# Tail of a vision tower: q, k and v made in two slots of half the tokens each, sixteen attention stages from a chunk's first slot on

## What was changed

TensorE's `project`, ScalarE's copies of q and v and VectorE's `keep_k` become two stages, 3 for the first half of the tokens and 4 for the second; all stages after them have numbers one higher, 16 in all. Stage `p` now stands in slot `p`, from slot 0 on. Stages 0, 1 and 2 are thereby one slot earlier, the first half of the projection too, and the rest stay in the slots they had. `LAG` goes from 3 to 2: `turn_z` and `end_sums` stand in slot 1, `end_root` and `end_tokens` in slot 2. VectorE has the attention stage of a slot ahead of `end_sums` and `end_tokens` instead of behind them. ScalarE's wait for the seven loads of expert weights, at the start of its tail program, now follows the 16 stages of chunk 0. Left out below is the same renumbering of later stages.

```diff
@@ -31,7 +31,7 @@
 
 CHUNKS = TOK // CH
 STEPS, END_STEPS = {"pe": 12, "act": 11, "dve": 50}, 12
-STAGES, LAG = 15, 3
+STAGES, LAG = 16, 2
 PLACE = {"var1": 5, "n1": 7, "k": 8, "sub": 13, "p0": 17, "p": 18, "o": 19, "h2": 20, "var2": 25, "n2_hl": 29,
          "logit": 30, "diff": 35, "g": 50}
 EPS = 1e-5
@@ -915,25 +915,24 @@
                         last = pe.transpose(bank[0:D, 6 + s, cols(t)], tok_n[:, t, :], ident[:, :])
                     last.then_inc(t_pe[s], 1)
 
-            def project(n):
-                for s in range(2):
-                    act_past(s, n, 3)
-                    if s == 0:
-                        if n >= 2:
-                            pe.wait_ge(e_dve[1], (n - 2) * END_STEPS + 2)
-                        else:
-                            act_past(0, n, 1)
+            def project(n, s):
+                act_past(s, n, 3)
+                if s == 0:
+                    if n >= 2:
+                        pe.wait_ge(e_dve[1], (n - 2) * END_STEPS + 2)
                     else:
-                        act_past(0, n, 4)
-                    mm(bank[0:D, 5, :], attn_sb[:, 0:D], xt[:, COLS[s]], start=True, stop=True).then_inc(t_pe[s], 1)
-                    if s == 1:
-                        dve_past(0, n, "k")
-                    mm(bank[0:D, 6, :], attn_sb[:, D:2 * D], xt[:, COLS[s]], start=True, stop=True).then_inc(t_pe[s], 1)
-                    act_past(1 - s, n, (3, 5)[s])
-                    for t in TILES[s]:
-                        last = mm(bank[:, 7, t % HT * 66:(t % HT + 1) * 66], xt[:, tok(t)],
-                                  attn_sb[:, 2 * D:3 * D + 2], start=True, stop=True, skip_group_check=True)
-                    last.then_inc(t_pe[s], 1)
+                        act_past(0, n, 1)
+                else:
+                    act_past(0, n, 4)
+                mm(bank[0:D, 5, :], attn_sb[:, 0:D], xt[:, COLS[s]], start=True, stop=True).then_inc(t_pe[s], 1)
+                if s == 1:
+                    dve_past(0, n, "k")
+                mm(bank[0:D, 6, :], attn_sb[:, D:2 * D], xt[:, COLS[s]], start=True, stop=True).then_inc(t_pe[s], 1)
+                act_past(1 - s, n, (3, 5)[s])
+                for t in TILES[s]:
+                    last = mm(bank[:, 7, t % HT * 66:(t % HT + 1) * 66], xt[:, tok(t)],
+                              attn_sb[:, 2 * D:3 * D + 2], start=True, stop=True, skip_group_check=True)
+                last.then_inc(t_pe[s], 1)
 
             def scores(n):
@@ -1060,23 +1059,23 @@
                     reorder(n)
                 elif at == 2:
                     turn_tokens(n)
-                elif at == 3:
-                    project(n)
-                elif at == 4:
+                elif at in (3, 4):
+                    project(n, at - 3)
+                elif at == 5:
                     scores(n)
-                elif at == 6:
+                elif at == 7:
...
+                elif at == 14:
                     turn_gates(n)
-                elif at == 14:
+                elif at == 15:
                     bias_sums(n)
 
@@ -1097,8 +1096,8 @@
                     down(c, p)
                     if p == LAG - 1 and c >= 1:
                         turn_z(c - 1)
-                    if c + 1 < CHUNKS and p >= 1:
-                        attention_stage(c + 1, p - 1)
+                    if c + 1 < CHUNKS:
+                        attention_stage(c + 1, p)
                     if p + 1 < PAIRS:
                         up(c, 2 * p + 3)
                     elif c + 1 < CHUNKS:
@@ -1107,8 +1106,6 @@
 
         @block.scalar
         def _(act):
-            act.wait_ge(ld_moe, 16 * NMOE)
...
@@ -1139,30 +1136,30 @@
                     root(n, "var1")
                 elif at == 2:
                     copy(n, lambda s: xt[0:D, COLS[s]], lambda s: bank[0:D, 6 + s, :], 2)
-                elif at == 3:
-                    for s in range(2):
-                        act.wait_ge(t_pe[s], n * STEPS["pe"] + 3)
-                        act.activation(q_t[:, COLS[s]], bank[0:D, 5, :], ACT.Copy).then_inc(t_act[s], 1)
-                        act.wait_ge(t_pe[s], n * STEPS["pe"] + 5)
-                        act.activation(flat(v_sb[:, PART[s], :]), bank[:, 7, 0:HT * 66], ACT.Copy).then_inc(t_act[s], 1)
-                elif at == 5:
+                elif at in (3, 4):
+                    s = at - 3
+                    act.wait_ge(t_pe[s], n * STEPS["pe"] + 3)
+                    act.activation(q_t[:, COLS[s]], bank[0:D, 5, :], ACT.Copy).then_inc(t_act[s], 1)
+                    act.wait_ge(t_pe[s], n * STEPS["pe"] + 5)
+                    act.activation(flat(v_sb[:, PART[s], :]), bank[:, 7, 0:HT * 66], ACT.Copy).then_inc(t_act[s], 1)
+                elif at == 6:
                     for s in range(2):
                         act.wait_ge(t_dve[s], n * STEPS["dve"] + PLACE["sub"])
...
@@ -1182,6 +1179,7 @@
 
             for at in range(STAGES):
                 attention_stage(0, at)
+            act.wait_ge(ld_moe, 16 * NMOE)
             rectify(0, 0)
             keep_spread(0, 0)
             rectify(0, 1)
@@ -1284,18 +1282,14 @@
                     settled(s)
                     done(s, dve.tensor_tensor(dst[:, PART[s], :], centred[:, PART[s], :], wide(row(s, 12)), ALU.mult), name)
 
-            def keep_k(n):
-                for s in range(2):
-                    pe_past(s, n, 4)
-                    done(s, dve.tensor_copy(k_t[:, COLS[s]], bank[0:D, 6, :]), "k")
-
-                for s in range(2):
-                    act_past(s, n, 5)
-                    done(s, dve.tensor_scalar(row(s, 5), v_sb[:, PART[s], D], 0.0, None, ALU.not_equal))
-                    done(s, dve.tensor_scalar(row(s, 6), v_sb[:, PART[s], D + 1], 0.0, None, ALU.not_equal))
-                for s in range(2):
-                    settled(s)
-                    done(s, dve.tensor_tensor(row(s, 13), row(s, 5), row(s, 6), ALU.mult))
+            def keep_k(n, s):
+                pe_past(s, n, 4)
+                done(s, dve.tensor_copy(k_t[:, COLS[s]], bank[0:D, 6, :]), "k")
+                act_past(s, n, 5)
+                done(s, dve.tensor_scalar(row(s, 5), v_sb[:, PART[s], D], 0.0, None, ALU.not_equal))
+                done(s, dve.tensor_scalar(row(s, 6), v_sb[:, PART[s], D + 1], 0.0, None, ALU.not_equal))
+                settled(s)
+                done(s, dve.tensor_tensor(row(s, 13), row(s, 5), row(s, 6), ALU.mult))
 
...
@@ -1398,24 +1392,24 @@
                     spreads(n, tok_h, 1)
                 elif at == 1:
                     normed(n, tok_n, 1, "n1")
-                elif at == 3:
-                    keep_k(n)
-                elif at == 4:
+                elif at in (3, 4):
+                    keep_k(n, at - 3)
+                elif at == 5:
                     less_maximum(n)
-                elif at == 5:
...
```

More of the change, by code:

```diff
@@ L1062, in attention_stage @@
                     turn_tokens(n)
-                elif at == 3:
-                    project(n)
-                elif at == 4:
+                elif at in (3, 4):
+                    project(n, at - 3)
+                elif at == 5:
                     scores(n)
-                elif at == 6:
+                elif at == 7:
                     turn_probabilities(n)
-                elif at == 7:
+                elif at == 8:
                     mix_values(n)
-                elif at == 8:
+                elif at == 9:
                     project_out(n)
-                elif at == 10:
+                elif at == 11:
                     turn_normed(n)
-                elif at == 11:
+                elif at == 12:
                     gate_scores(n)
-                elif at == 13:
+                elif at == 14:
                     turn_gates(n)
-                elif at == 14:
+                elif at == 15:
                     bias_sums(n)
@@ L1152, in attention_stage @@
                                        scale=float(D) ** -0.5).then_inc(t_act[s], 1)
-                elif at == 6:
+                elif at == 7:
                     copy(n, lambda s: flat(prob_t[:, PART[s], :]), lambda s: bank[:, (7, 5)[s], :], 7)
-                elif at == 9:
+                elif at == 10:
                     root(n, "var2")
-                elif at == 10:
+                elif at == 11:
                     copy(n, lambda s: x_hl[n % 2][:, COLS[s]], lambda s: bank[:, (7, 5)[s], :], 10)
-                elif at == 12:
+                elif at == 13:
                     for s in range(2):
```

## What the kernel has to compute

```python
h = tok(x)                     # Fourier layers over 64 images of 64x64 pixels, width 32, then fc1, fc2: one value a pixel
                               # a token is one row of 64 values; 64 images x 64 rows = 4096 tokens
n1 = layernorm(h)
q, k, v = n1 @ Wq.T + bq, n1 @ Wk.T + bk, n1 @ Wv.T + bv
row_mask = (q[:, :, 0] != 0) & (k[:, :, 0] != 0)
prob = softmax(where(row_mask, q @ k.T / sqrt(64), -1e9))       # within each image's 64 tokens
h = h + where(row_mask, prob, 0) @ v @ Wo.T + bo
n2 = layernorm(h)
top_w = softmax(top_k(n2 @ gate_w + gate_b, 2))                  # 2 of 16 experts
moe = sum(top_w * (relu(n2 @ w1[e] + b1[e]) @ w2[e] + b2[e]))    # all experts computed, F = 128
y = n2 + moe
out = h + layernorm(y) * gamma + beta
```

## Baseline

| | |
|---|---|
| time, median of 3 | 1820.73 us |
| the profiled execution's own time, and its span | 1813.91 us, 1812.0 us |
| TensorE (PE), weight loads (PEld) | 1633.6 us (90%), 954.7 us (53%) |
| VectorE (DVE), ScalarE (ACT), GpSimd (POOL) | 1076.8, 714.1, 91.2 us |
| 1472 to 1490 us: PE busy, mean granted clock | 3.75 us, 0.54 |
| 1490 to 1548 us (chunk 0's stages): PE busy, clock | 35.54 of 58 us, 0.55 |
| 1548 to 1616 us (chunk 0's slots) | 60.53 of 68 us, 0.95 |
| 1616 to 1686 us (chunk 1's slots) | 60.63 of 70 us, 0.95 |
| 1686 to 1756 us (chunk 2's slots) | 61.02 of 70 us, 0.93 |
| 1756 to 1812 us (chunk 3's slots and the end) | 39.22 of 56 us, 0.87 |
| L1267 and L1271 in chunk 1, two instructions each | 0.75 us and 0.75 us |

### One profiled run, no edit

The page is one execution under the profiler, slowest core; times in us unless marked ns, Lnnn a source line. Parts: engine busy times, 40 slices in busy tenths (PEclk is TensorE's granted clock), DMA queues, the critical chain, the costliest instruction groups (busy, mean ns, idle before and its releaser), DMA issues. The chain is left out here.

```text
span 1812.0 us, 98494 instructions
## 1 busy us (share of the span) xinstructions
PE 1633.6 (90%) x44176; PEld 954.7 (53%) x44176; DVE 1076.8 (59%) x1843; ACT 714.1 (39%) x960; POOL 91.2 (5%) x76
## 2 busy tenths in 40 slices
PE   8889999997899999989999998999999956988886
PEld 6756666666455555655555556343434324544442
DVE  6357777773677778647778773333333335465554
ACT  2223333332233333223333232655556532666564
POOL 0000000000000000000000000000000010232233
PEclk9889999998999999989999998999999975999898
DMA  7046656552688888448888871555555420000000
GB/s 241 13 120 167 169 171 165 165 155 54 214 280 275 280 281 269 157 124 277 271 280 277 271 257 43 128 121 121 123 118 126 116 79 1 6 1 13 6 1 12
DMA packets 133002, 269.54 MB, mean 149 GB/s; under 512 B 30365, under 2 KB 81118, under 8 KB 132766
## 3 DMA queue, kind: packets, MB, share of 16 engines
q1 hardware_dynamic: 95254, 154.87, 33.2%
q10 hardware_dynamic: 37640, 113.18, 16.7%
HBM read 138.99 MB, written 102.76 MB: 133 GB/s over the span
## 5 line engine op out<-in xcount | busy, mean ns | idle before, releaser
L522 ACT ACTIVATE b_buf<-ps 128x1024 f32<-128x1024 f32 x256 | 262.0, 1024 | 635.6 <-PE ps L403 622.0
L637 DVE STREAM_TRANSPOSE u_sb<-ps 128x1024 f32<-128x1024 f32 x256 | 312.7, 1221 | 153.5 <-PE ps L366 153.5
L655 DVE STREAM_TRANSPOSE y_sb<-ps 128x512 f32<-128x512 f32 x378 | 248.4, 696 | 224.2 <-PE ps L418 224.2
L403 PEld LDWEIGHTS ps<-consts,u_sb 64*64 64x64 f32 x16384 | 274.0, 137 | 124.3 <-issue 124.2
L403 PE MATMUL ps<-consts,u_sb 64*64 64x64 f32 x16384 | 299.5, 222 | 10.4 <-DVE u_sb L637 5.9
L645 DVE STREAM_TRANSPOSE x_turned_g<-b_buf 128x512 f32<-128x512 f32 x384 | 242.4, 671 | 0.0
L392 PE MATMUL ps<-x_in,conv_sb 64*64 64x512 f32 x1536 | 211.1, 617 | 32.8 <-ACT b_buf L522 19.2
L366 PE MATMUL ps<-tt,consts 64*64 64x256 f32 (+1 forms) x2048 | 215.2, 440 | 10.0 <-DMA tt<-mixed 9.8
L418 PE MATMUL ps<-x_turned_g,consts 32*64 32x256 f32 x6144 | 221.1, 393 | 3.3 <-issue 1.7
L418 PEld LDWEIGHTS ps<-x_turned_g,consts 32*64 32x64 f32 x6144 | 117.2, 133 | 126.5 <-issue 108.4
L428 PEld LDWEIGHTS ps<-consts,y_sb 128*32 128x32 f32 x7560 | 88.6, 112 | 116.7 <-DVE y_sb L655 108.7
(11 more groups left out here) (152 smaller groups left out, 1331.3 us busy)
## 6 DMA issues: line engine op xcount, KB each, us to landing
x_pixels<-b_buf ACTq DMA_DIRECT2D x192, 512.0 KB
x_in<-x_pixels SPq DMA_DIRECT2D x192, 512.0 KB, 5.2
mixw<-in_mix_w SPq DMA_DIRECT2D x150, 128.0 KB
tt<-mixed SPq DMA_DIRECT2D x512, 30.0 KB
mixw<-in_mix_w ACTq DMA_DIRECT2D x10, 640.0 KB
tt<-mixed SPq DMA_DIRECT2D x268, 20.0 KB
tt<-mixed ACTq DMA_DIRECT2D x244, 20.0 KB
x_in<-in_x_cols SPq DMA_DIRECT2D x64, 64.0 KB, 2.0
```

Source lines behind the costliest of these rows:

```text
L403: last = mm(x_ps[x * 64:(x + 1) * 64, y, t * 64:(t + 1) * 64], u_sb[y * 64:(y + 1) * 64, t * 128 + x * 64:t * 128 + (x + 1) * 64], inv_h[y ...
L522: act.activation(b_buf[u][:, :], x_f, ACT.Gelu).then_inc(act_b, 1)
L637: dve.transpose(u_sb[:, :].rearrange("p (x o b) -> p o x b", o=C, b=2), u_ps.rearrange("p k (n o q) -> p o (k n) q", o=C, q=4)).then_inc(d ...
L655: last = dve.transpose(y_to[:, :].rearrange("p (k c q) -> p c k q", c=C, q=4)[:, n * 16:(n + 1) * 16], ps[:, banks + 4 * n:banks + 2 + 4 * ...
```

## On the chip

The kernel needs nearly the same time, 0.39% less.

The changed kernel takes 1811.18 us (median of 20 runs, 1803.67 to 1820.56), the kernel before 1819.06 us in the same comparison (median of 20, 1808.63 to 1832.71). The ratio is 0.9961, 95% interval 0.9944 to 0.9979: about 7.1 us faster (0.0039 x 1819), between 3.8 and 10.2 us.

The account below looks back on a forecast made before the run. It took the tail's unoverlapped opening and each chunk's first slots to change the time: 9.7 + 1 + 2 x 0.5 = 11.7 us, 11 likeliest; 1820.7 - 11 = 1809.7 us, 1805 to 1814.5 us in 8 cases of 10.

Parts of the forecast that it names:

- The opening: Tail's opening, chunk 0's first attention chain through TensorE, ScalarE and VectorE: 3.6 + 6.1 = 9.7 us counted as gain.
- 3.6 us of a copy that waited for loads it does not need: Tail's opening: TensorE ends the reorder at 1484.96 us, ScalarE copies only at 1488.56, released by the expert-weight load; 3.6 us saved.
- 6.1 us of two VectorE steps slowed by GpSimd: Tail's opening: centring (2.44 us) and squares (5.17 us) should finish before GpSimd starts, saving 1.69 + 4.42 = 6.1 us.
- The later norm may still meet GpSimd: Tail's opening: the later norm's end may still meet GpSimd, so 11 us taken as likeliest instead of the 11.7 us sum.
- The slots: First slots of each chunk: TensorE's work unchanged, only waits can go; 1 us for chunk 0, 0.5 us each for two more.
- the low clock behind the projection: First slots of a chunk: low clock after the projection may vanish or move to the new wait; counted as nothing.
- ScalarE's wait for the last sum of the output norm: Chunk 1's first slots: the 3.04 us wait is not gone, now ahead of slot 2's relu; six `down` take about 26.3 us.

## Afterwards

### Why the prediction was right, and which step of it was not

**Main cause.** ScalarE no longer waits for the expert weights at the start of its tail program. With that wait moved and nothing else, the kernel took 1805.62 us against 1815.69 us (ratio 0.9936, 0.9902 to 0.9969). With everything else and not the wait, it took 1818.55 us (ratio 1.0011, 0.9978 to 1.0044). The full change has ratio 0.9961 (0.9944 to 0.9979), which cannot be told from that of the wait alone. The wait was worth about 9 us in the opening: GpSimd's weight work, released by the same loads, no longer runs beside VectorE's first norm, and ScalarE's copy no longer waits for these loads.

**The opening, forecast at 9.7 us: right.** It was put together from 3.6 us of a copy that waited for loads it does not need and 6.1 us of two VectorE steps slowed by GpSimd. From the reorder's start to the turn of the token norm the profiles show 17.78 us before, 8.40 us after (9.4 us less), and 7.67 us with the wait moved alone. The two parts also hold apart. ScalarE's copy was done 7.9 us after the reorder's start before (1489.22) and 4.1 us after it in the changed kernel (1493.39), which is 3.8 us for the forecast 3.6. Further, with GpSimd's weight work held back in the kernel before, the steps took 0.75 us each instead of 2.44 and 5.17 us, and ScalarE's copy to the turn of the norm took 6.1 us less. Over the whole opening the change gives 8.9 us (64.62 to 55.68 us).

The Trainium skill, page "SBUF — State Buffer", section "Who interferes with whom", says that a VectorE instruction with two SBUF inputs and a GpSimd instruction that reads SBUF shut each other out for a whole instruction, and that tensor_reduce on trn2 never contends. The traces agree. The squares (both inputs in SBUF) took 5.17 us beside a GpSimd piece of 4.67 us, the reduce ahead of them 0.75 us for two beside a GpSimd cast, as in later chunks. VectorE's copy of k out of PSUM took its usual 0.68 us beside a GpSimd piece of 4.50 us in the changed kernel.

**The later norm may still meet GpSimd: it did**, in one step, 1.52 us instead of 0.75. This depends on when the loads land. With the wait moved alone they landed 1.0 us later after the reorder's start, and the step was through before GpSimd began.

**The slots, forecast at 1 us for chunk 0 and 0.5 us each for chunks 1 and 2: this step failed.** It said that TensorE's work stays the same and only waits can go, and it counted nothing for the low clock behind the projection. The first two profiles show 2.3 us, near the forecast 2, but that is luck. From the first slot to the end the old slots took 266.1, 262.4 and 260.0 us in three profiles (the kernel before, with ScalarE's wait alone moved, and with GpSimd's weight work held back), the new ones 263.8 and 262.6 us (the full change, and without the wait's move), and the timed runs of the new slots without the wait's move show nothing either way.

What the profiles show in its place is the reverse: no wait went, and a stretch at the low clock did. TensorE's idle time in a chunk is the length of its stretch less TensorE's busy time:

| | old slots, three profiles | new slots |
|---|---|---|
| chunk 0, idle | 7.4, 7.0, 7.6 us | 7.5, 7.6, 7.4 us |
| chunk 0, busy | 59.9, 61.4, 58.4 us | 58.1, 56.6, 58.1 us |
| chunks 1 and 2, idle | 8.6 to 9.5 us | 10.3 to 10.4 us |
| chunk 1, busy | 60.7, 59.3, 59.3 us | 59.3, 59.3 us |
| chunk 2, busy | 62.3, 60.8, 60.8 us | 60.3, 60.3 us |

The third profile of the new slots in chunk 0 is that of the kernel with `end_root` and `end_tokens` one slot later, whose chunk 0 is the same program. With the old slots the matmuls behind the projection of both halves ran at the lower of the clock's two levels (0.63 us instead of 0.39) in 7 of 9 chunks (in the other two the clock had fallen ahead of it). With the new slots, one half a slot, they did in none of 9. In chunk 0 that leaves all three new profiles (64.2 to 65.6 us) under all three old ones (66.0 to 68.5 us). It is no firm price, since the same old slots spread by 2.5 us there, with the clock between 0.93 and 0.97.

**Where this gain went in chunks 1 and 2.** The forecast kept ScalarE's wait for the last sum of the output norm at its old 3.04 us. It measured 5.03 us, as `end_root` now stands ahead of slot 2's relu. TensorE, which had stood 2.7 us in this part of the chunk for the token norm, stands 2.89 us for that relu, its idle time over the whole chunk grows by 0.9 to 1.8 us, and a stretch at the low clock follows the wait in both chunks. Chunks 1 and 2 took 69.67 and 70.68 us, against 68.78 and 69.39 us with the old slots in the kernel whose wait alone was moved, and 70.11 and 71.32 us in the kernel before, where the clock was lower. With `end_root` and `end_tokens` one slot later and `turn_z` and `end_sums` left where the change put them, TensorE's idle time fell to 7.2 us a chunk, slots 0 to 5 of chunk 1 from 26.75 to 21.87 us and the tail from 319.5 to 304.7 us, with one execution at 1794.62 us.

**Chunk 3 has no term in the forecast, and the new slots do not set it.** Its stretch to the end took 57.93 and 58.12 us with the new slots and 57.40, 55.80 and 55.94 us with the old ones. TensorE's wait for the relu behind `end_root` is 1.84 to 1.86 us in all five. In the three longer ones the next `down` took 1.98 us, in the other two 1.08 us: it was the clock.

**Total.** 1809.7 us was forecast and 1811.2 us measured. As a difference, 11 us was forecast and 7.1 us measured (3.8 to 10.2), so the likeliest case was too large: about 9 us of opening, and from the slots nothing that these runs can show.

### What to carry to other kernels

A wait at the head of an engine's program holds all that follows, so put it before the first instruction that needs its data; and look at what else the same semaphore releases, for some two thirds of the opening's gain (6.1 of 9.4 us) was VectorE no longer working beside GpSimd. When stages are pulled forward, the waits of other work in the same slot come forward too: here a square root placed one slot too early, ahead of the relus in ScalarE's queue, took back in chunks 1 and 2 what the better spread of q, k and v brought. Two single profiles whose slots differ by 2 us say nothing before the granted clock of the stretches is compared.

### What the runs showed of the hardware that was not expected

A short TensorE wait cost more than the wait. With `end_root` and `end_tokens` one slot later, TensorE's idle time fell by 3.2 us in each of chunks 1 and 2, yet they shortened by 4.87 and 5.87 us (69.67 to 64.80, 70.68 to 64.81). TensorE's busy time for the same matmuls fell by 1.65 and 2.71 us, as its clock went from 0.98 and 0.95 to 1.00.

The same wait need not have the same price. Behind 1.84 us of idle time in chunk 3 the clock fell in the kernel before, and the next `down` took 1.98 us. Behind 1.85 us at the same place, with only ScalarE's load wait moved, it stayed up and the `down` took 1.08 us.

The clock also fell without a wait. In the kernel before, the projection of both halves in one slot was followed by matmuls of 0.63 us, the projection of one half by the usual 0.39 us.

The clock of the same stretch differs between runs: chunk 0 with the new slots had 0.97 in 65.54 us and 1.00 in 64.23 us, chunk 0 with the old slots 0.95, 0.93 and 0.97. The Trainium skill, page "TensorE: Matmul & The Clock Gate", section "Part 1: The HAM clock gate", says of the number of matmuls at the low clock, at a kernel's start, that "it's run-variable"; by these clocks that holds here in mid-kernel too.

An untouched program of 1.48 ms spread by 8 us over six profiles. That is as large as the effect under study, which is why the tail was measured from its own first matmul.
